# Batch 1's causal q and k projections: one whole copy out of PSUM by ScalarE or VectorE in turn, and the high and low halves made by GpSimd

## The chip, the cores and the metric

The kernel runs on 1 core of one Trainium2 chip. The metric is the device time of one launch in microseconds (us), as the median of several runs.

## The reference, cut to what matters

The network is a gated stack of four blocks on `x` (2 batches x 512 tokens x 128): a cross-attention (L0), a quantised feed-forward, a second attention block (L1) and a last feed-forward. The change lies in the first attention of L1, the causal self-attention `a1` with 16 heads of 32 dimensions:

```python
xn = _ln(x, lnx_g, lnx_b)
yn = _ln(y, lny_g, lny_b)
q = jnp.einsum('bsc,hcd->bhsd', xn, wq)
k = jnp.einsum('btc,hcd->bhtd', yn, wk)
v = jnp.einsum('btc,hcd->bhtd', yn, wv)
a = jax.nn.softmax(jnp.einsum('bhsd,bhtd->bhst', q, k) * D ** (-0.5), axis=-1)
if causal:
    mask = (jnp.arange(t)[None, :] > jnp.arange(s)[:, None]).astype(a.dtype)
    a = a * mask
o = jnp.einsum('bhst,bhtd->bhsd', a, v)
```

## The kernel before

All engines run programs written out by hand, tied by counting semaphores. The causal attention is a loop over 32 heads n (16 of batch 0, then 16 of batch 1), with two more turns to drain it. For each head TensorE makes four 128x512 tiles of scores in banks S0 to S3 (`scores`, L688), VectorE takes each row's maximum (L1621), ScalarE writes the exponentials to `pring` (L1224), GpSimd masks the diagonal block of each tile (L988), and TensorE transposes the ten blocks below the diagonal in three pieces (L444). ScalarE (L1208) and VectorE (L1593) copy the pieces to `arena`. Every four heads TensorE multiplies with the values (L724), GpSimd spreads the inverse row sums (`rdx`, L996) and VectorE normalises (L1613). TensorE's order in turn n is: scores (n,0) and (n,1), pieces 0 and 1 of head n-1, in every fourth turn a part of the values, scores (n,2) and (n,3), piece 2 of head n-1, then values or projections.

The scores are computed in the fp32r type with operands split in a high and a low half: the 128 rows of a stacked operand hold, for one head, (high, low) combinations of 32 rows each, so that one matmul sums all products. The halves are made per projection. There are 16 projections m, four (q, k, q, k) for each set t of eight heads: m is q when even and k when odd, and t = m // 4. A projection is one 128x512 matmul into a bank (L674). Before the change each is read out of PSUM twice: ScalarE writes the high half (`high_half`, L1182), VectorE subtracts it from the bank for the low half (`low_half`, L1566) and counts `lo_ready`. m = 0 to 3 come ahead of the loop, m = 4 to 7 in turns 1 and 3. The projections m = 8 to 15, those of batch 1, are issued in turns 6, 8, ..., 20 and read out in turns 7, 9, ..., 21.

Once the four projections of a set are complete, SyncE's queue copies them to the stacks by DMA (L863), four DMAs of 256 KB for each pair of heads j:

```python
sp.wait_ge(lo_ready, 4 * t + 4)
stack_up(t, j, 0, 2, stacked[j])
```

TensorE waits for `stacked[j]` at the first head of each pair. So the set t = 2 is asked for first by head 16 and t = 3 by head 24, and the projections that complete them are m = 11 (turn 13) and m = 15 (turn 21). ScalarE and VectorE take up these projections at fixed places of their own order: ScalarE between the second and third exponential of the turn, VectorE at its end, behind the copies of the pieces. `hid` holds the halves of the set t = 0 early in the loop and later the normalised output of each group of four heads; SyncE has read set 0 out of it long before the first projection of batch 1.

Of the kernel before, what the change touches and what calls it, by code (L numbers as in the profile page):

```python
# [39 lines left out]
NT = 4  # L40
# [42 lines left out]
def build(nc, x, ctx_in, w64, w128, wf0, wa1, wa2, wa2kv, wf1, rows, cols, out):  # L83
    with ExitStack() as st:
# [3 lines left out]
        def sem(name):  # L88
            return st.enter_context(nc.semaphore(name))
# [99 lines left out]
        def bank(res):  # L189
            return ps[:, BANKS[res], :]  # L190
# [39 lines left out]
        f0_done = sem("f0_done")  # L230
        hi_ready = sem("hi_ready")
        lo_ready = sem("lo_ready")
        stacked = [sem(f"stacked{j}") for j in range(HG)]
        first_stack = [sem(f"first_stack{e}") for e in range(2)]
        V_act, V_dve = sem("V_act"), sem("V_dve")
# [15 lines left out]
        def claim(pe, res, key, read_by=None, filled_by=None):  # L251

            if res in last:
                pe.wait_ge(*last[res])
            if read_by is None:
                frees[res] += 1
                read_by = (bank_free[res], frees[res])
            if filled_by is None:
                fulls[res] += 1
                filled_by = (bank_full[res], fulls[res])  # L260
            where[key], filled_when[key], read_when[key], last[res] = res, filled_by, read_by, read_by
# [131 lines left out]
        def projection(m):  # L393

            return "qk"[m % 2], m // 2 % 2, m // 4

        def next_projections(n):

            if n in (0, 2):
                return [(4 + n, "B"), (5 + n, "A")]  # L400
            return [(5 + n // 2, "B")] if n % 2 == 0 and 6 <= n <= 20 else []

        def part(name, t):
            return all_sides[t][:, ("qh", "ql", "kh", "kl").index(name), :, :]

        def halves_free(eng, m):

            if projection(m)[2] == 3:
                for j in range(HG):
                    eng.wait_ge(stacked[j], stack_count(1, j))  # L410

        def stack_count(t, j):

            return 16 * 4 * (t if j == 0 else t + 1)
# [25 lines left out]
        def _(pe):  # L440
# [223 lines left out]
            def project(m, res):  # L664

                which, e, t = projection(m)
                b, g = t // 2, 2 * (t % 2) + e
                if which == "q":
                    pe.wait_ge(xnT_ready, nthT("a1", b))
                else:  # L670
                    pe.wait_ge(ynT_ready, b + 1)
                w, src = (wa1_sb[:, 0, :], xnT) if which == "q" else (wa1_sb[:, 1, :], ynT)
                claim(pe, res, ("qk", m), read_by=(lo_ready, m + 1))
                filled(pe.matmul(bank(res), w[:, g * P:(g + 1) * P], src[:, b, :], start=True, stop=True), ("qk", m))  # L674

            def scores(n, i):
# [214 lines left out]
        def _(pool):  # L891
# [88 lines left out]
            power("a1", batches=[0])  # L980
            power("ln1", batches=[1])

            for n in range(NHB):
                for i in range(NT):

                    pool.wait_ge(exp1_done, NT * n + i + 1)
                    blk = pring[:, n % 2, i, i * P:(i + 1) * P]
                    pool.affine_select(out=blk, in_=blk, compare_op=ALU.is_gt, fill=0.0, base=0,  # L988
                                       pattern=[[1, P]], channel_multiplier=-1).then_inc(masked, 1)
                if n % HG == HG - 1:  # L990

                    k = n // HG
                    pool.wait_ge(rd1_ready, k + 1)
                    if k:
                        pool.wait_ge(RT_ready, k)
                    pool.tensor_copy(rdx[:, :, :, :], rd1[:, :, :].rearrange("p h t -> p t h").unsqueeze(3)  # L996
                                     .to_broadcast([P, NT, HG, D1])).then_inc(rdx_ready, 1)
                if n == 0:
                    power("a1", batches=[1])
# [14 lines left out]
        def _(act):  # L1014
# [162 lines left out]
            def high_half(m):  # L1177

                which, e, t = projection(m)
                halves_free(act, m)  # L1180
                res = await_bank(act, ("qk", m))
                act.activation(part(which + "h", t)[:, e, :], bank(res), ACT.Copy,  # L1182
                               scale=float(D1) ** -0.5 if which == "q" else 1.0).then_inc(hi_ready, 1)
# [31 lines left out]
            for n in range(NHB + 2):  # L1215
                if 1 <= n <= NHB:
                    pt_copy(n - 1, 0)
                if value_tile(n - 1) and value_tile(n - 1) % 2 == 0:
                    copy_values(value_tile(n - 1))
                for u in range(2):  # L1220
                    if n < NHB:
                        for i in range(2 * u, 2 * u + 2):
                            act.wait_ge(nm1_ready, NT * n + i + 1)
                            release(act.activation(pring[:, n % 2, i, :], bank(f"S{i}"), ACT.Exp,  # L1224
                                                   bias=nm1[:, n % 8, i:i + 1], accum_out=den1[:, n % 8, i:i + 1]),
                                    ("s1", n, i))
                    if u == 0 and 1 <= n <= NHB and n % 2 == 0:
                        pt_copy(n - 1, 2)
                    if u == 0:
                        for m, _ in next_projections(n - 1):  # L1230
                            high_half(m)
                if n == 0:
                    copy_values(2)
                if n >= HG and n % HG == 1:
                    sums_across(n // HG - 1)
                if n == 5:
                    a1_evac(1)
# [25 lines left out]
        def _(dve):  # L1263
# [295 lines left out]
            def low_half(m):  # L1559

                which, e, t = projection(m)
                scale = float(D1) ** -0.5 if which == "q" else 1.0
                dve.wait_ge(hi_ready, m + 1)
                halves_free(dve, m)
                res = await_bank(dve, ("qk", m))
                ins = dve.scalar_tensor_tensor(part(which + "l", t)[:, e, :], bank(res), scale,  # L1566
                                               part(which + "h", t)[:, e, :].bitcast(F32), ALU.mult, ALU.subtract)
                release(ins, ("qk", m))
# [34 lines left out]
            def normalise(k):  # L1603

                dve.wait_ge(RT_ready, k + 1)
                if k == 0:

                    for e in range(2):
                        dve.wait_ge(first_stack[e], 16 * 4)
                    for j in range(1, HG):  # L1610
                        dve.wait_ge(stacked[j], stack_count(0, j))
                await_bank(dve, ("o1", k))
                release(dve.tensor_tensor(hid[:, k // NG, k % NG, :], bank("A"), RT[:, :], ALU.mult),  # L1613
                        ("o1", k))

            for n in range(NHB + 2):
                for u in range(2):
                    if n < NHB:
                        for i in range(2 * u, 2 * u + 2):
                            await_bank(dve, ("s1", n, i))  # L1620
                            dve.tensor_reduce(nm1[:, n % 8, i:i + 1], bank(f"S{i}"), AX.X, ALU.max,  # L1621
                                              negate=True).then_inc(nm1_ready, 1)
                    if 1 <= n <= NHB and (u == 0 or n % 2):
                        pt_copy(n - 1, 1 + u)
                    if u == 0 and HG <= n <= NHB and n % HG == 0:
                        inverse_sums(n // HG - 1)
                    if u == 0 and value_tile(n - 1) and value_tile(n - 1) % 2:
                        copy_values(value_tile(n - 1))
                for m, _ in next_projections(n - 1):
                    low_half(m)  # L1630
                if n == 0:
                    copy_values(3)
                    ln_stats("a1", 1, x1)
                if n == 2:
                    ln_norm("a1", 1, x1)
                if n >= HG and n < NHB and n % HG == 3:
                    normalise(n // HG - 1)
                if n == NHB:

                    for j in range(HG):  # L1640
                        dve.wait_ge(stacked[j], stack_count(3, j))
                    for b in range(NB):
                        did(dve.tensor_tensor(xb[:, b, :, :], x1[:, b, :, :], row4("a1_li1_b"), ALU.add))
                    settle()

                    add_to_xb(0, "li1")
                    ln_stats("a1f", 0, xo)
                if n == NHB + 1:
                    normalise(NGRP - 1)
# [122 lines left out]
```

## Time and profile before

| | us |
|---|---|
| median of 3 runs | 397.04 (395.81 to 398.46) |
| the profiled execution's own time | 393.52 |
| its span, from the first to the last instruction | 391.5 |
| VectorE busy in the span | 288.1 |
| ScalarE busy | 269.5 |
| GpSimd busy | 121.9 |

The span is the time between the first and the last instruction of the profiled execution, 2.0 us shorter than its time. The causal loop runs from about 117 to 251 us of it. The mean granted clock of TensorE was 0.952 of full speed.

### The profile page before, as it was taken

The page shows a single profiled execution, that of the slowest core. Times are in us where ns is not written, and L with a number is a line of the kernel's source. Part 1 is how long each engine was busy: PE and PEld are TensorE (multiplying, and loading weights), DVE is VectorE, ACT ScalarE, POOL GpSimd, SP SyncE. Part 2 cuts the span into 40 slices and gives each one's busy share as a digit, 9 for nine tenths or more (in the row PEclk, how much of TensorE's full clock was granted, in tenths as well). Part 3 has the DMA queues.
Part 4 walks back from the last instruction along what each step waited for, and adds up shares of the span by engine and source line. Part 5 has one row for each costly group of instructions (what it writes and reads, how often), then busy time and mean ns, then how long its engine had stood idle before and what let it go on. Part 6 is the DMA issues. An engine that isn't in the chain of part 4 may idle for free.

```text
span 391.5 us, 6859 instructions
## 1 busy us (share of the span) xinstructions
PE 327.2 (84%) x2134; PEld 232.9 (59%) x2134; DVE 288.1 (74%) x740; ACT 269.5 (69%) x953; POOL 121.9 (31%) x227
## 2 busy tenths in 40 slices
PE   4889998636478879898998899988957999987796
PEld 4868987413225545565655555765644788764556
DVE  0777779578869976898989989646585987945515
ACT  2478897656447997989989899516217888754060
POOL 1327574147413231332323333211112533421200
PEclk9999999966579998999999999999996999999999
DMA  6800000000039799105941984000000000000001
GB/s 215 339 3 1 2 3 0 0 1 3 0 71 214 149 202 199 28 2 120 210 102 39 211 183 163 2 2 0 2 1 0 3 2 0 3 0 0 2 0 54
DMA packets 6907, 24.74 MB, mean 63 GB/s; under 512 B 1451, under 2 KB 1528, under 8 KB 6136
## 3 DMA queue, kind: packets, MB, share of 16 engines
q1 hardware_dynamic: 6872, 24.31, 25.8%
q8 instruction: 17, 0.28, 0.3%
q14 instruction: 18, 0.15, 0.1%
HBM read 7.00 MB, written 0.52 MB: 19 GB/s over the span
## 4 chain that ended last, share of the span: by engine, by line
PE 46%; DVE 21%; ACT 17%; DMA 5%; issue 5%; SPq 3%; POOL 1%; DVEq 0%; ACTq 0%
PE ps L444 8%; ACT pring L1224 7%; PE ps L541 7%; PE ps L561 7%; PE ps L618 5%; PE ps L601 5%; DVE nm L1621 4%; PE ps L470 3%; SPq L863 3%; PE ps L724 3%; ACT arena L1100 3%; DVE xn L1302 3%; DMA stack<-sides 3%; PE ps L688 2%; ACT arena L1208 2%
## 5 line engine op out<-in xcount | busy, mean ns | idle before, releaser
L1621 DVE TENSOR_REDUCE nm<-ps 128x1 f32<-128x512 f32 x128 | 81.4, 680 | 16.0 <-PE ps L688 15.9
L1224 ACT ACTIVATE pring<-ps,nm 128x512 f32<-128x512 f32 x128 | 88.7, 721 | 4.3 <-DVE nm L1621 4.2
L1100 ACT ACTIVATE arena<-ps,nmx 128x77 f32<-128x77 f32 x256 | 79.1, 342 | 15.3 <-DVE nmx L1393 15.0
L988 POOL TENSOR_SCALAR_AFFINE_SELECT pring<-pring 128x128 f32<-128x128 f32 x128 | 37.1, 293 | 82.8 <-ACT pring L1224 82.8
L688 PE MATMUL ps<-stack 128*128 128x512 f32 x128 | 54.8, 490 | 6.7 <-DMA stack<-hid 3.4
L1100 ACT ACTIVATION_READ_ACCUMULATOR arena<-ps,nmx 128x1 f32 x256 | 57.1, 223 | 0.0
L953 POOL TENSOR_TENSOR arena<-arena,rden 128x616 f32<-128x616 f32 x32 | 39.2, 1224 | 52.9 <-DVE rden L1402 52.9
L444 PE MATMUL ps<-ident,pring 128*128 128x128 f32 x320 | 47.1, 277 | 7.2 <-ACT arena L1208 5.6
L444 PEld LDWEIGHTS ps<-ident,pring 128*128 128x128 f32 x320 | 37.0, 141 | 21.1 <-POOL pring L988 9.8
L561 PEld LDWEIGHTS ps<-arena 128*128 128x128 f32 x320 | 38.9, 191 | 13.2 <-DVE arena L1409 11.8
L944 POOL TENSOR_TENSOR rstd<-var,minus_half 128x4 f32<-128x4 f32 x18 | 18.4, 1022 | 89.5 <-DVE var L1295 89.5
L561 PE MATMUL ps<-arena 128*128 128x128 f32 x320 | 42.2, 279 | 4.8 <-DVE arena L1409 4.8
L541 PE MATMUL ps<-arena,xnT 128*128 128x320 f32 x128 | 42.7, 459 | 1.9 <-ACT xnT L1036 1.1
L688 PEld LDWEIGHTS ps<-stack 128*128 128x128 f32 x128 | 22.2, 191 | 28.3 <-ACT pring L1224 17.4
L1409 DVE COPY arena<-ps 128x384 f32<-128x384 f32 x64 | 28.0, 478 | 11.1 <-PE ps L444 10.9
L1208 ACT ACTIVATE arena<-ps 128x512 f32<-128x512 f32 (+1 forms) x48 | 28.4, 592 | 8.7 <-PE ps L444 8.7
L1393 DVE TENSOR_REDUCE nmx<-ps 128x8 f32<-128x616 f32 x32 | 25.5, 798 | 11.6 <-PE ps L541 11.1
L1224 ACT ACTIVATION_READ_ACCUMULATOR pring<-ps,nm 128x1 f32 x128 | 30.7, 240 | 0.0
L444 PE MATMUL ps<-ident,arena 128*128 128x128 f32 x200 | 27.7, 273 | 1.9 <-POOL arena L953 0.8
L541 PEld LDWEIGHTS ps<-arena,xnT 128*128 128x128 f32 x128 | 23.2, 201 | 10.0 <-issue 3.3
L1593 DVE COPY arena<-ps 128x384 f32<-128x384 f32 x48 | 26.3, 549 | 0.3 <-PE ps L444 0.2
L1126 ACT ACTIVATE hid<-ps,cols_sb 128x512 f32<-128x512 f32 x24 | 16.0, 685 | 13.0 <-PE ps L601 12.8
(146 smaller groups left out, 517.6 us busy)
## 6 DMA issues: line engine op xcount, KB each, us to landing
stack<-sides SPq DMA_DIRECT2D x32, 256.0 KB, 4.9
stack<-arena SPq DMA_DIRECT2D x16, 256.0 KB, 5.0
stack<-hid SPq DMA_DIRECT2D x12, 256.0 KB, 5.1
wa_sb<-in_wa SPq DMA_DIRECT2D x1, 1536.0 KB, 13.6
early<-in_w SPq DMA_DIRECT2D x2, 512.0 KB, 7.2
stack<-hid SPq DMA_DIRECT2D x8, 128.0 KB, 2.5
arena<-in_wa SPq DMA_DIRECT2D x1, 1024.0 KB, 4.8
pring<-in_wf SPq DMA_DIRECT2D x1, 768.0 KB, 9.7
```

What stands on the lines that cost most here:

```text
L444: m = pe.transpose(bank(res)[0:width, t * parts:(t + 1) * parts], src(t), ident[0:parts, 0:parts])
L541: m = pe.matmul(bank(res)[:, 0:4 * HS], xnT[:, b, t * P:(t + 1) * P], FK[:, b, c0:c0 + 4 * HS], start=True, stop=True)
L561: m = pe.matmul(bank(res)[:, t * P:(t + 1) * P], PTc[:, j % 4, k, :], VO[:, b, half * (NCH // 2) + k, :], start=(half == 0 and k == 0), st ...
L688: filled(pe.matmul(bank(f"S{i}"), stack[:, j, 0, e, i * P:(i + 1) * P], stack[:, j, 1, e, :], start=True, stop=True), ("s1", n, i))
L953: pool.tensor_tensor(pv, pv, rden[:, j % 4, :].unsqueeze(2).to_broadcast([P, 8, M]), ALU.mult).then_inc(pn_ready, 1)
L988: pool.affine_select(out=blk, in_=blk, compare_op=ALU.is_gt, fill=0.0, base=0, pattern=[[1, P]], channel_multiplier=-1).then_inc(masked, 1)
L1100: ins = act.activation(Pc[:, i % PC_SLOTS, h * HS:h * HS + M], bank(where[key])[:, h % 4 * HS:h % 4 * HS + M], ACT.Exp, bias=nmx[:, i % 4, ...
L1208: release(act.activation(pt_piece(n, piece), src, ACT.Copy), key)
L1224: release(act.activation(pring[:, n % 2, i, :], bank(f"S{i}"), ACT.Exp, bias=nm1[:, n % 8, i:i + 1], accum_out=den1[:, n % 8, i:i + 1]), ( ...
L1409: release(dve.tensor_copy(PTc[:, j % 4, k0:k1, :].rearrange("p k n -> p (k n)"), bank(res)[:, 0:(k1 - k0) * P]), key)
L1593: release(dve.tensor_copy(pt_piece(n, piece), src), key)
L1621: dve.tensor_reduce(nm1[:, n % 8, i:i + 1], bank(f"S{i}"), AX.X, ALU.max, negate=True).then_inc(nm1_ready, 1)
```

## The change

For m = 8 to 15, one engine reads the bank, once: ScalarE for q (with the scale), VectorE for k. It writes the whole projection to one of two free quarters of `hid` and counts `whole_ready`, which also frees the bank. GpSimd then makes both halves from there, `tensor_copy` for the high one (f32 to fp32r) and `tensor_tensor` with a subtraction for the low one, behind the four masks of the turn, and counts `lo_ready`. The writers wait before they overwrite a quarter of `hid` until the halves made from it are complete, and `normalise` of group 6 waits for all of them, since it writes to the same quarter.

```diff
+        def whole(m):
+            return hid[:, 1, 2 + m % 2, :]
+
+        def whole_free(eng, m):
+            if m == EARLY + m % 2:
+                for e in range(2):
+                    eng.wait_ge(first_stack[e], 16 * 4)
+                for j in range(1, HG):
+                    eng.wait_ge(stacked[j], stack_count(0, j))
+            else:
+                eng.wait_ge(lo_ready, m - 1)
...
-                claim(pe, res, ("qk", m), read_by=(lo_ready, m + 1))
+                claim(pe, res, ("qk", m), read_by=(lo_ready, m + 1) if m < EARLY else (whole_ready, m - EARLY + 1))
...
+            def late_halves(m):
+                which, e, t = projection(m)
+                high = part(which + "h", t)[:, e, :]
+                pool.wait_ge(whole_ready, m - EARLY + 1)
+                halves_free(pool, m)
+                pool.tensor_copy(high, whole(m)).then_inc(late_hi, 1)
+                pool.wait_ge(late_hi, m - EARLY + 1)
+                pool.tensor_tensor(part(which + "l", t)[:, e, :], whole(m), high.bitcast(F32), ALU.subtract)\
+                    .then_inc(lo_ready, 1)
...
+                for m, _ in next_projections(n - 1):
+                    if m >= EARLY:
+                        late_halves(m)
...
                         for m, _ in next_projections(n - 1):
-                            high_half(m)
+                            if m < EARLY:
+                                high_half(m)
+                            elif projection(m)[0] == "q":
+                                whole_free(act, m)
+                                res = await_bank(act, ("qk", m))
+                                release(act.activation(whole(m), bank(res), ACT.Copy, scale=float(D1) ** -0.5),
+                                        ("qk", m))
...
+                if k == NGRP - 2:
+                    dve.wait_ge(lo_ready, 4 * NT)
...
                 for m, _ in next_projections(n - 1):
-                    low_half(m)
+                    if m < EARLY:
+                        low_half(m)
+                    elif projection(m)[0] == "k":
+                        whole_free(dve, m)
+                        res = await_bank(dve, ("qk", m))
+                        release(dve.tensor_copy(whole(m), bank(res)), ("qk", m))
```

`EARLY` is 8 (2 * NT). The pieces of the diff belong, from the top, to the helpers shared by all engines, TensorE's `project`, GpSimd's program (`late_halves` and the loop, behind the masks of head n), ScalarE's loop, and VectorE's `normalise` and loop.

## Rows read from the trace of the kernel before

**Rows 1.** The page: busy time of each engine and its share of the span.

```profile
PE 327.2 (84%) x2134; PEld 232.9 (59%) x2134; DVE 288.1 (74%) x740; ACT 269.5 (69%) x953; POOL 121.9 (31%) x227
```

**Rows 2.** Groups of instructions, 150 to 215 us: busy us, mean ns, idle before.

```profile
L1566 DVE SCALAR_TENSOR_TENSOR arena<-ps,arena 128x512 fp32r<-128x512 f32 x4 | 2.7, 684 | 0.3 <-ACT arena L1182 0.3
L1573 DVE COPY early<-ps 128x512 f32<-128x512 f32 x2 | 1.4, 681 | 0.0
```

**Rows 3.** Timeline of DVE and ACT, end of turn 7: start, us, instruction, [idle before].

```profile
153.28 0.68 DVE L1566 SCALAR_TENSOR_TENSOR arena<-ps,arena 128x512 fp32r<-128x512 f32 x1
153.88 0.68 DVE L1613 TENSOR_TENSOR hid<-ps,xn 128x512 f32<-128x512 f32 x1
...
154.27 0.60 ACT L1208 ACTIVATE arena<-ps 128x512 f32<-128x512 f32 x1 [0.44 <-PE ps L444]
155.20 0.69 ACT L1224 ACTIVATE pring<-ps,nm 128x512 f32<-128x512 f32 x1 [0.33 <-DVE nm L1621]
```

**Rows 4.** Chain that ended last, 115 to 255 us: start, us, what.

```profile
214.41 5.12 DMA stack<-sides
```

**Rows 5.** Timeline of TensorE and VectorE: head 24's first scores, turn 21's low half.

```profile
211.60 0.68 DVE L1566 SCALAR_TENSOR_TENSOR sides<-ps,sides 128x512 fp32r<-128x512 f32 x1
...
219.67 0.70 PE L688 MATMUL ps<-stack 128*128 128x512 f32 x2 [0.84 <-DMA stack<-sides]
```

**Rows 6.** Timeline of SyncE's queue and TensorE: set 2 and head 16.

```profile
179.09 0.58 SPq L863 DMA_DIRECT2D stack<-arena  x1
...
181.13 2.60 SPq L863 DMA_DIRECT2D stack<-arena  x2
...
186.34 0.73 PE L688 MATMUL ps<-stack 128*128 128x512 f32 x2
```

**Rows 7.** DMA issues between 182 and 183.3 us: count, KB each, median us to landing.

```profile
stack<-arena SPq DMA_DIRECT2D x2, 256.0 KB, 4.9
```

**Rows 8.** Timeline of ACT and DVE, turn 9.

```profile
160.58 0.63 ACT L1182 ACTIVATE arena<-ps 128x512 fp32r<-128x512 f32 x1
161.06 0.73 ACT L1224 ACTIVATE pring<-ps,nm 128x512 f32<-128x512 f32 x1
...
161.24 0.69 DVE L1566 SCALAR_TENSOR_TENSOR arena<-ps,arena 128x512 fp32r<-128x512 f32 x1 [0.31 <-ACT arena L1182]
```

**Rows 9.** Timeline of POOL: masks of turn 21 and the rdx copy of turn 7.

```profile
156.45 0.61 POOL L996 COPY xn<-rd 128x512 f32<-128x512 f32 x1 [2.25 <-DVE rd L1601]
...
212.28 0.29 POOL L988 TENSOR_SCALAR_AFFINE_SELECT pring<-pring 128x128 f32<-128x128 f32 x1 [0.38 <-ACT pring L1224]
```

**Rows 10.** Groups of POOL's instructions, whole span.

```profile
L935 POOL TENSOR_TENSOR r<-r,bo_tg 128x512 f32<-128x512 f32 x2 | 2.5, 1272 | 0.0
...
L977 POOL TENSOR_SCALAR hid<-hid 128x512 bf16<-128x512 f32 x8 | 12.1, 1517 | 8.0 <-ACT hid L1171 8.0
...
L919 POOL TENSOR_SCALAR pring<-pring,winv 128x512 f32<-128x512 f32 x3 | 2.1, 692 | 0.0
```

**Rows 11.** Timeline of POOL and DVE at the end of the loop.

```profile
250.43 1.64 DVE L1643 TENSOR_TENSOR sides<-x,rows_sb 128x512 f32<-128x512 f32 x2
...
250.57 0.94 POOL L996 COPY xn<-rd 128x512 f32<-128x512 f32 x1 [0.72 <-DVE rd L1601]
```

**Rows 12.** Timeline of TensorE and ScalarE, turns 6 to 7 and 10 to 11.

```profile
145.13 0.52 PE L444 MATMUL ps<-ident,pring 128*128 128x128 f32 x3 [1.91 <-ACT arena L1208]
...
150.57 0.68 ACT L1224 ACTIVATE pring<-ps,nm 128x512 f32<-128x512 f32 x1
...
163.66 0.52 PE L444 MATMUL ps<-ident,pring 128*128 128x128 f32 x3 [0.57 <-ACT arena L1208]
...
167.45 0.68 ACT L1224 ACTIVATE pring<-ps,nm 128x512 f32<-128x512 f32 x1
```

**Rows 13.** Windows: us, busy of PE, PEld, DVE, ACT, POOL, PEclk, DMA share, GB/s.

```profile
146.00:148.00 2.00, 2.00 (x11) 0.84 (x3) 0.00 (x0) 2.00 (x7) 0.60 (x3) 0.60 0.95 223
...
116.00:117.00 1.00, 0.00 (x0) 0.00 (x0) 0.00 (x0) 0.09 (x1) 0.00 (x0) 1.00 0.92 201
```

More of the change, by code:

```diff
@@ L232, in build @@
         lo_ready = sem("lo_ready")
+        whole_ready, late_hi = sem("whole_ready"), sem("late_hi")
         stacked = [sem(f"stacked{j}") for j in range(HG)]
@@ L404, in part @@
             return all_sides[t][:, ("qh", "ql", "kh", "kl").index(name), :, :]
+        EARLY = 2 * NT
+        def whole(m):
[8 more added lines that the diff above has]
+                eng.wait_ge(lo_ready, m - 1)
         def halves_free(eng, m):
```

## Prediction

> **What bounds the kernel now.** I read the page's engine shares first [rows 1]: no engine is full over the whole span, VectorE comes nearest among those the change touches, and GpSimd has room. So the totals decide nothing, and the causal loop (117 to 251 us) must be read by its waits. In the chain that ended last the loop passes from ScalarE to VectorE and TensorE and back in every turn, and at two places it goes through the stacking DMAs. Next the groups by line [rows 2]: VectorE's low half takes 0.68 us, and VectorE's copy of the values, the nearest thing to the new copy of k (128x512 out of PSUM), takes 0.68 too. Instructions of one engine overlap a little, so what one really takes of its engine is the distance to the next start: 0.60 us for the low half (153.28 to 153.88) [rows 3].
>
> Then I follow one set to its heads. Set 3 is complete when the low half that starts at 211.60 ends, 212.28. SyncE issues the four DMAs of the first pair; the last of them, from 214.41, takes 5.12 us [rows 4] and lands at 219.53. Head 24's first scores start at 219.67, after 0.84 us in which TensorE waited for just that DMA [rows 5]. So the end of m = 15 sets the start of head 24 today, 7.39 us later, with no slack at all. Set 2 is nearly as tight. Its DMAs start at 179.09, the fourth at 181.13 [rows 6]; with the 4.9 us from issue to landing that DMAs issued about there take [rows 7] it lands at about 186.0. Head 16's first scores start at 186.34 behind other work of TensorE, so the slack is about 0.3 us, an estimate from those rows.
>
> **What the change takes away.** A ScalarE copy of a bank takes 0.48 us of its engine (160.58 to 161.06) [rows 8]. For q (m = 8, 10, 12, 14) VectorE loses 0.60 us. At the end of these turns ScalarE waits for a maximum of the next head: its copy of piece 0 starts at 154.27 and would let the exponential start 0.48 us later, at 154.75, but this starts at 155.20 [rows 3]. So the gain is bounded by 0.45; I take 0.43, four times. The same pattern stands in turns 11, 15 and 19. For k (m = 9, 11, 13, 15) ScalarE loses the high half, 0.48 us, and it is ScalarE that is back to back there; VectorE also loses a wait of 0.31 us for the high half [rows 8], so the next maxima keep up, and its whole copy costs what the low half did [rows 2]. The gain is 0.48, four times. The sum of all eight is 4 x 0.43 + 4 x 0.48 = 3.64 us. A bank freed by one reader, up to 1 us earlier, gains nothing: the next projection into it is two turns away.
>
> **What it adds.** GpSimd gets eight copies and eight subtractions. The nearest rows for 128x512 are a copy of 0.61 us [rows 9] and a two-input operation of 1.27 us [rows 10]: 1.88 us for each projection, 15 us in all beside the 121.9 us it is busy. Neither row writes fp32r. A subtraction that writes bf16 takes 1.52 us where the f32 form of that operation takes 0.69, a factor of 2.2 [rows 10]; so the two-input one lies between 1.27 and 2.8 us. I take 1.27, because fp32r has the width of f32. The halves stand behind the masks of the turn. In turn 21 VectorE ends the whole copy at about 212.28 but the last mask runs from 212.28 to 212.57 [rows 9]; it moves with the rest. With about 0.06 us between the two dependent instructions, lo_ready for m = 15 comes 0.22 + 0.61 + 0.06 + 1.27 = 2.16 us later than the low half ended before. I call this delay D. Its bounds are 1.88 (no masks ahead, no gap) and 3.7.
>
> What is queued behind the halves on GpSimd: the masks of the next head and, in turns 7, 11, 15 and 19, the rdx copy. The rdx copy waited 2.25 us for VectorE [rows 9], so the halves fit ahead of it. In the other turns, as 9, the next head's mask comes some 0.7 us later than before, and the transposes want it only about 1.5 us after it was ready before. Cost nothing; with a slow subtraction of 2.8 us this cover is gone and each such turn may lose up to 0.8 us. The waits for a free quarter of `hid` and the one in `normalise` of group 6 (at 249 us, 35 us behind m = 15) are met long before.
>
> Might GpSimd and VectorE slow each other? Beside VectorE's maxima the rdx copy takes 0.61 us [rows 9]; beside VectorE's addition of two SBUF tensors it takes 0.94 [rows 11]. So I add nothing in the loop, where every large VectorE instruction reads PSUM. The Trainium skill (SBUF — State Buffer, "SBUF: two separate sides") says that the two share a pair of ports as an exclusive lock, held for a whole instruction, against VectorE instructions with two SBUF inputs or in a 2-port mode; by that rule, too, the loop's VectorE work stays outside it, and were it inside, each half could wait up to 0.68 us and D would be 3.5.
>
> **The sum.** Head 16: m = 11 is complete D later, less the gains of m = 8, 9 and 10, 0.43 + 0.48 + 0.43 = 1.34. The last DMA lands at 186.0 + 2.16 - 1.34 = 186.8 and the scores start at 186.96, 0.62 us later than before, after a wait of some 2.2 us on TensorE. Of the 0.62, the 0.43 of m = 12 comes back behind it (ScalarE's copy of piece 0 no longer waits for a maximum), so the turn ends 0.2 us late: all gains up to there are lost. From there m = 13 and 14 gain 0.48 + 0.43 = 0.91, the gain of m = 15 falls into the second wait, and m = 15 is complete at -0.91 + 0.2 + 2.16 = +1.4 us against before. Since head 24 started at the landing already, it and all behind it are late by just that. In terms of D it is 2D - 2.9: the delay is paid twice. The profiled execution goes from 393.52 to 394.9 us (its span to 392.9), and the median, by the same step, from 397.04 to 398.4. The forecast is 398.4; with D at 1.88 it is 397.9, with 0.2 us of error in each slack about 399.
>
> **The rivals.**
> (a) TensorE's clock falls after a wait. After a wait of 1.91 us at 143.2 [rows 12] the window from 146 to 148 shows a granted clock of 0.60, so most of it at 1.2 GHz instead of 2.4 [rows 13]. From the transposes of piece 2 to the exponential of the next turn it then takes 5.44 us (145.13 to 150.57), against 3.79 for the same steps four turns later (163.66 to 167.45) [rows 12]: 1.65 us. Against it: around 116 us, with no matmul in a whole microsecond, the clock stayed at 1.00 [rows 13]. The new waits are about 2.2 us (head 16) and 3 us (head 24). One fall gives 400.1, two give 401.7. The Trainium skill (TensorE: Matmul & The Clock Gate, Part 1) says that the half rate is the default which activity lifts, so that waits for DMAs in a kernel may bring it back; by that the second wait would cost the 1.65.
> (b) GpSimd's subtraction into fp32r takes the slow path: D = 3.6, 2D - 2.9 = 4.3, 401.3 us; the masks' lost cover or the clock add 1 to 2. It would decide from about D = 3.4. Nothing in the trace shows an fp32r write by GpSimd.
> (c) The other side: my reading of what head 16 and 24 wait for is wrong, or the DMAs land sooner, and no wait replaces the removed work: 397.04 - 3.64 = 393.4. For it speaks that ScalarE's chain is full in most turns; against it, the 0.84 us of waiting for that very DMA [rows 5].
> (d) Only head 24 waits, since the slack at head 16 is larger than the 0.3 us I worked out: gains of m = 8 to 14, 3.16, against one D of 2.16: 396.0.
>
> **How the numbers follow.** Forecast 0.42; (a) 0.20; (b) 0.16; (c) 0.10; (d) 0.12. The range from 394.5 to 402.0 leaves out (c) and the upper part of (b). About 1%, 4.0 us, is what a measurement of this kernel can tell from no change. Slower by over that, above 401.0, are most of (b), the double fall of (a): 0.17. Faster, under 393.1, is a part of (c): 0.03. The rest, 0.80, is within 1%.
>
> **What would show it.** In the profile after: GpSimd copies of 0.61 and subtractions of 1.27 us; ScalarE's copies out of the projection banks down from eight to four in the loop's second part; TensorE waiting for the stacking DMAs of set 2 for about 2 us ahead of head 16 and of set 3 for about 3 us ahead of head 24; the distance from m = 15's completion to head 24 unchanged at 7.4 us. It would be wrong if the subtraction takes over 2 us, if the granted clock falls near 190 or 224 us, or if no DMA wait stands ahead of head 16.

## The result: 1.4% slower, two waits of 2.3 and 3.3 us in front of heads 16 and 24

| | before | change |
|---|---|---|
| median of 4 runs, us | 397.03 (395.81 to 398.46) | 400.62 (398.42 to 402.64) |
| profiled execution, its span | 393.52, 391.5 | 402.64, 400.7 |
| mean granted clock | 0.952 | 0.940 |

The ratio is 1.0137, with a 95% interval of 1.0087 to 1.0187: 3.6 us where 1.4 were forecast. Here and below a ratio leaves out the executions that took over 1.5% longer than the fastest of the same kernel (four of ten in e2; three of ten in e8, with its traced one), while a median is over all of them. The page of the changed kernel, for [rows 1]:

```profile
PE 331.8 (83%) x2134; PEld 236.8 (59%) x2134; DVE 285.8 (71%) x736; ACT 267.7 (67%) x949; POOL 136.1 (34%) x243
```

VectorE and ScalarE are busy for 4.1 us less together, GpSimd for 14.2 us more. The groups of the changed kernel by line and shape (busy us, mean ns of one, idle before), the first three from 150 to 185 us, then two over the loop:

```profile
L1008 POOL TENSOR_TENSOR sides<-hid,sides 128x512 fp32r<-128x512 f32 x4 | 5.1, 1274 | 0.3
L1008 POOL TENSOR_TENSOR arena<-hid,arena 128x512 fp32r<-128x512 f32 x4 | 5.1, 1272 | 0.3
L1006 POOL CAST arena<-hid 128x512 fp32r<-128x512 f32 x4 | 2.4, 611 | 0.0
L1674 DVE COPY hid<-ps 128x512 f32<-128x512 f32 x4 | 2.7, 680 | 0.0
L1267 ACT ACTIVATE hid<-ps 128x512 f32<-128x512 f32 x4 | 2.4, 604 | 0.0
```

So each instruction costs what [rows 9, 10] and [rows 2] gave. GpSimd's timeline (start, us, instruction, [idle before]) shows them in place: turn 7 with the rdx copy behind, then turn 21; the last row is turn 24's last mask.

```profile
155.83 0.29 POOL L1016 TENSOR_SCALAR_AFFINE_SELECT pring<-pring 128x128 f32<-128x128 f32 x1 [0.37 <-ACT pring L1255]
156.07 0.61 POOL L1006 CAST arena<-hid 128x512 fp32r<-128x512 f32 x1
156.77 1.27 POOL L1008 TENSOR_TENSOR arena<-hid,arena 128x512 fp32r<-128x512 f32 x1
157.98 0.61 POOL L1027 COPY xn<-rd 128x512 f32<-128x512 f32 x1
...
216.97 0.61 POOL L1006 CAST sides<-hid 128x512 fp32r<-128x512 f32 x1 [0.18 <-issue]
217.66 1.28 POOL L1008 TENSOR_TENSOR sides<-hid,sides 128x512 fp32r<-128x512 f32 x1
...
231.59 0.29 POOL L1016 TENSOR_SCALAR_AFFINE_SELECT pring<-pring 128x128 f32<-128x128 f32 x1 [0.38 <-ACT pring L1255]
```

SyncE's queue and TensorE, the answers to [rows 5, 6]:

```profile
182.55 19.17 SPq L880 DMA_DIRECT2D stack<-arena  x16
...
189.97 1.19 PE L705 MATMUL ps<-stack 128*128 128x512 f32 x2 [2.28 <-DMA stack<-arena]
...
219.01 3.40 SPq L880 DMA_DIRECT2D stack<-sides  x4
...
226.33 0.70 PE L705 MATMUL ps<-stack 128*128 128x512 f32 x2 [3.28 <-DMA stack<-sides]
```

The subtraction that ends at 218.94 releases the DMA at 219.01, and head 24 starts 7.32 us behind that, as before (212.35 to 219.67). VectorE's copies of m = 11 and m = 15 end at 180.38 and 216.61 in this trace, the subtractions at 182.48 and 218.94, so D is 2.10 and 2.33 us; the second has the 0.18 us of idle time behind the last mask in it, which the row of 216.97 shows. Head 16 now waits too, where it stood behind other work before [rows 6].

**A measure that leaves other stages out.** The spans differ by 9.2 us, but 1.9 of them lie before turn 7's last mask and 2.2 behind the loop. Both stages change from trace to trace whatever the kernel: turn 7 takes 5.74 to 5.80 us in some and 4.14 to 4.16 in others, and from the last head's last mask to the end of the span it is 141.9 us in the trace of before, 145.6 in that of experiment e1 and 142.3 in that of e9. In turn 7 the difference goes with the granted clock, before (first row, most of it at 1.2 GHz) and in e1 (second, 2.4 GHz):

```profile
146.00:150.00 4.00, 4.00 (x18) 2.31 (x11) 1.10 (x2) 2.04 (x7) 0.89 (x4) 0.57 1.03 227
146.00:150.00 4.00, 4.00 (x30) 1.87 (x28) 1.60 (x3) 3.61 (x11) 1.18 (x4) 1.00 0.99 219
```

Yet TensorE had waited alike ahead of it in both, 1.91 us before [rows 12] and 1.90 in e1:

```profile
145.77 0.52 PE L470 MATMUL ps<-ident,pring 128*128 128x128 f32 x3 [1.90 <-ACT arena L1250]
```

Behind the loop it goes the other way for these two: from 368 to 376 us the clock is 1.00 before and 0.59 in e1. I therefore compare the stretch from the start of turn 7's last mask to that of turn 24's, which holds all the edits; the rows of GpSimd give both ends (155.83 and 231.59 above, so 75.76 us; before, 153.90 and 224.56, so 70.66). Experiment e5 ran the same change again. In the tables every time but the stretch and the waits is counted from turn 7's last mask; "turns 8 to 15" ends at turn 15's last mask.

| | turns 8 to 15 | set 2's first DMA | head 16 | set 3's first DMA | head 24 | stretch | TensorE's waits for a stacking DMA |
|---|---|---|---|---|---|---|---|
| before | 33.27 | 25.19 | 32.44 | 58.45 | 65.77 | 70.66 | 0, 0.84 |
| change | 32.63 | 26.72 | 34.14 | 63.18 | 70.50 | 75.76 | 2.28, 3.28 |
| change again (e5) | 32.58 | 26.68 | 34.15 | 61.86 | 69.16 | 74.05 | 2.33, 3.26 |

The two traces of the change agree up to head 16. Then the first one loses 1.7 us against the second, most of it in the windows where its granted clock is low. Windows of the first trace (us, busy of PE, PEld, DVE, ACT, POOL, PEclk, DMA share, GB/s):

```profile
184.00:188.00 4.00, 3.69 (x45) 2.16 (x43) 3.54 (x7) 3.60 (x11) 1.09 (x4) 1.00 0.98 200
188.00:192.00 4.00, 2.03 (x7) 1.76 (x8) 1.75 (x3) 0.39 (x2) 2.20 (x4) 0.72 1.04 213
192.00:196.00 4.00, 4.00 (x18) 2.68 (x17) 2.20 (x6) 3.65 (x10) 1.62 (x5) 0.86 0.96 214
224.00:228.00 4.00, 1.67 (x10) 1.56 (x11) 1.16 (x2) 0.43 (x1) 0.06 (x1) 0.91 0.96 199
228.00:232.00 4.00, 4.00 (x17) 2.98 (x16) 3.80 (x9) 3.80 (x12) 1.68 (x5) 0.66 1.01 223
```

Head 16 waited from about 187.7 to 189.97, and the clock has a mean of 0.72 in the window from 188 to 192, so a part of it ran at 1.2 GHz instead of 2.4; the same follows the wait ahead of 226.33 (0.66). The same two stretches of e5's trace, behind waits as long:

```profile
188.00:192.00 4.00, 4.00 (x19) 2.52 (x20) 3.05 (x6) 2.90 (x9) 1.66 (x4) 1.00 1.00 200
...
224.00:228.00 4.00, 4.00 (x19) 3.05 (x18) 3.68 (x8) 3.88 (x11) 1.56 (x5) 0.57 0.99 218
```

At head 16 its clock stayed at 1.00; behind head 24 it fell too.

### The profile page after: what moved, and what is told of

Same layout as the page of the kernel before. It is cut to its first block, busy times and chain, and to the rows that moved or that the text cites. A ratio compares the mean times of both kernels' runs of the same rounds, so it can differ in the third digit from the quotient of the medians.

```text
span 400.7 us, 6863 instructions
## 1 busy us (share of the span) xinstructions
PE 331.8 (83%) x2134; PEld 236.8 (59%) x2134; DVE 285.8 (71%) x736; ACT 267.7 (67%) x949; POOL 136.1 (34%) x243
## 4 chain that ended last, share of the span: by engine, by line
PE 52%; DVE 19%; ACT 16%; issue 5%; DMA 4%; POOL 2%; SPq 1%; DVEq 0%; ACTq 0%; POOLq 0%
PE ps L461 9%; PE ps L558 7%; PE ps L578 6%; ACT pring L1255 6%; PE ps L635 5%; PE ps L618 5%; PE ps L705 4%; PE ps L741 3%; DVE nm L1660 3%; PE ps L691 3%; PE ps L487 3%; ACT arena L1131 3%; DVE xn L1339 2%; PE ps L508 2%; ACT arena L1239 2%
## 5 line engine op out<-in xcount | busy, mean ns | idle before, releaser
L705 PE MATMUL ps<-stack 128*128 128x512 f32 x128 | 57.3, 514 | 10.5 <-DMA stack<-sides 3.3
L461 PE MATMUL ps<-ident,pring 128*128 128x128 f32 x320 | 49.3, 286 | 6.7 <-ACT arena L1239 5.4
L461 PEld LDWEIGHTS ps<-ident,pring 128*128 128x128 f32 x320 | 38.9, 147 | 21.4 <-POOL pring L1016 9.1
L705 PEld LDWEIGHTS ps<-stack 128*128 128x128 f32 x128 | 23.3, 204 | 31.6 <-issue 17.7
L1255 ACT ACTIVATION_READ_ACCUMULATOR pring<-ps,nm 128x1 f32 x128 | 29.8, 232 | 0.0
```

Source lines behind the costliest of these rows:

```text
L461: m = pe.transpose(bank(res)[0:width, t * parts:(t + 1) * parts], src(t), ident[0:parts, 0:parts])
L705: filled(pe.matmul(bank(f"S{i}"), stack[:, j, 0, e, i * P:(i + 1) * P], stack[:, j, 1, e, :], start=True, stop=True), ("s1", n, i))
```

## The experiments

Two theories at first: the delay of the halves is paid twice, once for each set, through m = 11 and m = 15 alone; or the new work of GpSimd costs in every turn. The gains of q and k were open as well. In each diff `WHOLE` is the set of projections that take the new way; the others are read out as before. Where `lo_ready` is then counted by two engines, each of them also waits for the count of the projection before its own.

The expectations of e1 to e4 name a stretch from turn 6's first mask to head 24's first scores. It holds turn 7, and so what the clock did there: it is 73.95 us before and 72.49 in e1, which by itself would speak for theory G. But turn 7 takes 5.79 us before and 4.16 in e1, 1.63 less, and with these added e1 is at 74.1, as theory S had it. In e4, whose turn 7 takes 4.14, it is 76.28, and 77.9 in the same way (theory S: 78.2 without a fall). e2 has 76.87 (77.4) and e3 73.03 (73.0), both with a turn 7 as long as before's. The tables keep to the stretch that starts behind turn 7.

**e1 and e2: q alone, k alone.**

```diff
-                    if m < EARLY:
+                    if m not in WHOLE:
```

This is cut to one of the places where the change asks for m. `WHOLE` is `[8, 10, 12, 14]` in e1 and `[9, 11, 13, 15]` in e2.

> Only the four q projections (m = 8, 10, 12, 14) go by one whole copy and GpSimd; k (m = 9, 11, 13, 15), among them the two that complete a set, are read out as before. Measure: the stretch from turn 6's first mask to head 24's first scores, 73.95 us in the trace of before and 78.63 in that of the change. Theory S (the loss is GpSimd's later completion of a set, paid as waits for the stacking DMAs; the removed VectorE work of q gains nothing, as TensorE is back to back there): 73.9 to 74.1 us, no wait of over 1 us for a stacking DMA at head 16 or 24, total within 0.3 us of before. Theory G (the forecast's: each q gains 0.43): 72.2 us. Theory M (what costs is GpSimd's work ahead of the masks and the rdx copy): 75.5 us or more, total about 1.8 us above before.

> Only the four k projections go by one whole copy and GpSimd; q as before. Theory S: nearly all of the loss is here: 78.3 to 79 us for the stretch if the clock falls behind head 16's wait, about 77.4 if not; waits for the DMAs of some 2.3 us ahead of head 16 and 3.3 ahead of head 24; total 3 to 4 us above before. Theory G: 1.7 us longer than the change itself, 80.3. Theory M: half of the loss, 76.3.

**e3 and e4: all but the last of each set, the last alone.** The same edit, with `WHOLE = [8, 9, 10, 12, 13, 14]` in e3 and `[11, 15]` in e4.

> The change, but the two projections that complete a set, m = 11 and m = 15, are read out as before by ScalarE and VectorE. Theory S: no added DMA wait, the gains of m = 9 and 13 stay, 2 x 0.48: the stretch 73.0 us, total about 1 us below before. Theory M: three quarters of the GpSimd work is still there, 77.4 us. Theory G: 71.3 us.

> Only m = 11 and m = 15 go by the whole copy and GpSimd. Theory S: the whole loss, without the gains of m = 9 and 13: 79.2 to 79.6 us for the stretch with a fall of the clock behind head 16's wait (78.2 without), total 4 to 5 us above before. Theory M: a quarter of the loss, 75.1 us.

| | turns 8 to 15 | set 2's first DMA | head 16 | set 3's first DMA | head 24 | stretch | waits | median, ratio to before |
|---|---|---|---|---|---|---|---|---|
| e1, q | 33.10 | 25.09 | 32.72 | 58.62 | 65.94 | 70.84 | 0.39, 0.95 | 396.98, 1.0042 [1.0014, 1.0070] |
| e2, k | 32.68 | 26.80 | 33.92 | 61.41 | 68.71 | 73.61 | 2.00, 3.04 | 398.87, 1.0056 [1.0026, 1.0085] |
| e3, all but the last | 32.61 | 24.62 | 32.19 | 57.57 | 64.89 | 69.79 | 0.34, 0.96 | 394.17, 0.9956 [0.9929, 0.9984] |
| e4, the last alone | 33.18 | 27.29 | 34.42 | 62.43 | 69.75 | 74.97 | 2.00, 3.06 | 399.73, 1.0100 [1.0052, 1.0148] |

The delay is paid through the last projection of each set: with m = 11 and 15 as before, the same change is 0.4% faster than before; those two alone make it 1.0% slower. Four executions of e2 took 402.27 to 404.60 us at mean granted clocks of 0.926 to 0.931, the other six 396.13 to 400.06 at 0.938 to 0.952. TensorE in e3 and in e2 at heads 16 and 24:

```profile
187.63 0.70 PE L714 MATMUL ps<-stack 128*128 128x512 f32 x2 [0.34 <-DMA stack<-arena]
...
220.33 0.70 PE L714 MATMUL ps<-stack 128*128 128x512 f32 x2 [0.96 <-DMA stack<-sides]
```

```profile
188.52 0.70 PE L714 MATMUL ps<-stack 128*128 128x512 f32 x2 [2.00 <-DMA stack<-arena]
...
223.31 0.70 PE L714 MATMUL ps<-stack 128*128 128x512 f32 x2 [3.04 <-DMA stack<-sides]
```

e1 shows that q gains next to nothing: 0.17 us in turns 8 to 15. But its median is 1.8 us above before, with an interval that leaves out 1, where its stretch is only 0.18 us longer and the expectation was a total within 0.3 us of before. In its trace the part behind the loop is 3.7 us longer than before's, with the low clock from 368 to 376; whether that is the rest of the median, and whether it comes by chance, is not shown. And e3 against before gives all gains ahead of set 2: its first DMA goes out 0.57 us sooner (25.19 - 24.62), where the forecast had 1.34.

**e5: the change again**, beside e6 to e8 on one chip.

> The changed kernel itself, on the chip and beside the runs of the following. The stretch from turn 7's last mask to turn 24's last mask is 70.66 us before and 75.76 in the first trace of the change, of which 1.65 us are laid to the granted clock that fell behind head 16's wait. All theories: 75.8 with such a fall, 74.1 without, total 3 to 5 us above before.

Its median is 399.76, ratio 1.0104 [1.0048, 1.0160]; its trace is in the first table. Between e3 and e5 only m = 11 and 15 differ, so D follows from them: 26.68 - 24.62 = 2.06 us at set 2, and from head 16 to set 3's first DMA 27.71 - 25.38 = 2.33.

**e6: a longer delay.** One more GpSimd copy of 0.61 us ahead of the halves of m = 11 and 15.

```diff
+                if m in (11, 15):
+                    pool.tensor_copy(RTX[:, :], whole(m))
```

> The change, with one more GpSimd copy of the whole (0.61 us, 0.7 with its gap) ahead of the halves of m = 11 and m = 15 alone; it leaves nothing else out. Theory S: paid once at each DMA wait: both waits 0.7 us longer (3.0 and 4.0 us), the stretch 1.4 us longer than the change's at the same clock (75.5 without a fall, 77.1 with one). If only one of the two waits binds: 0.7 longer. Theory M (GpSimd's time as such): 2 of 8 projections by a third longer, 0.3 us.

Set 2's first DMA goes out at 27.28, 0.60 us later than in e5, and head 16 starts at 34.54, 0.39 later, after a wait of 2.68 us (2.33 in e5; 3.0 were expected). So the longer delay reaches head 16, by less than its whole size. Here the clock fell in this trace and not in e5's, so that the second half of the test (stretch 78.76, median 402.61, ratio 1.0147 [1.0065, 1.0229]) can't be read as 2 x 0.61: it is inconclusive. Windows of e6 at the two waits:

```profile
188.00:192.00 4.00, 3.34 (x12) 2.77 (x12) 1.91 (x4) 1.26 (x4) 0.94 (x1) 0.50 0.99 200
...
228.00:232.00 4.00, 4.00 (x16) 3.44 (x15) 3.30 (x7) 2.95 (x8) 1.10 (x3) 0.50 0.99 219
```

**e7: matmuls that nobody reads fill the waits**, four ahead of head 16's scores and six ahead of head 24's.

```diff
+                if n in (16, 24):
+                    pe.wait_ge(*last["B"])
+                    for _ in range({16: 4, 24: 6}[n]):
+                        pe.matmul(bank("B")[:, 0:256], wa1_sb[:, 0, 0:P], xnT[:, 1, 0:256], start=True, stop=True)
```

> The change, with unread matmuls on TensorE (128x256, f32) ahead of the waits for the stacking DMAs: 4 at head 16 and 6 at head 24, so that TensorE is busy through most of both waits; no result uses them. Theory C (the falls of the granted clock behind the new waits cost about 1.6 us each time they happen): granted clock 1.00 from 186 to 196 us in its trace, stretch 74.1 to 74.4 us, the median some 1 us below that of the change. If the clock is not a part of it: stretch and median as the change's, or later by what the matmuls overrun.

The same windows of e7, at 1.00:

```profile
188.00:192.00 4.00, 4.00 (x21) 2.52 (x20) 3.14 (x7) 3.74 (x11) 1.69 (x5) 1.00 1.00 221
...
224.00:228.00 4.00, 3.54 (x20) 2.45 (x19) 4.00 (x9) 4.00 (x12) 1.97 (x6) 1.00 1.00 221
```

The stretch is 73.87 us, close to e5's (74.05), since the DMAs are awaited all the same, but the median is 397.70, 2.1 us below e5's, with a ratio of 1.0063 [1.0025, 1.0102]. The interval overlaps that of e5, 1.0048 to 1.0160. For the clock as the reason speaks that seven of the ten executions of e7 have a mean granted clock of 0.952 or 0.953 and one of the four of e5, which with 398.28 us is also the fastest of them. So falls of the clock behind the waits are a part of the change's median, by the medians some 2 us, but the size is not settled. The Trainium skill (TensorE: Matmul & The Clock Gate, Part 1) calls the half rate the default that activity lifts; the rows agree that a stretch without matmuls may end in it, and e5's head 16 shows that it need not.

**e12: GpSimd's load elsewhere.** The same extra copy as in e6, in the six other projections.

```diff
+                if m not in (11, 15):
+                    pool.tensor_copy(RTX[:, :], whole(m))
```

> The change, with one more GpSimd copy of the whole ahead of the halves of m = 8, 9, 10, 12, 13 and 14, which complete no set. Theory S: turns 8 to 15 as in the change, 32.6 us, the stretch of turns 7 to 24 at 73.9 to 74.1 us at a full clock. Theory M (masks and the rdx copy wait behind the halves and hold up TensorE): 0.3 to 0.6 us more in each of those turns, 2 to 3.5 us on the stretch.

Stretch 73.82, turns 8 to 15 in 32.64, waits of 2.23 and 3.03 us: nothing is lost (one execution, 396.91). The cover that the forecast named for the masks holds, with 0.6 us more on it.

**e10 and e11: why q gains so little.** TensorE is made lighter: the value projections of batch 1 have 64 columns instead of 512 (the other columns of the values are left out), in e10 on the kernel before and in e11 on e1, one execution of each.

```diff
+                cols = 64 if t >= NT else HID
```

> Before, with the projections of the values of batch 1 (one each in turns 8, 12, 16, 20) narrowed from 512 to 64 columns, so that some 0.9 us of TensorE's work is gone from each of these turns; the other columns of those values are left out and are not what the reference has. It is the base for e11. All theories: turns 8 to 15 take 33.27 us as before or less; that number is read against e11's.

> e1 (only the q projections by one whole copy and GpSimd), with the same columns of the values of batch 1 left out as in e10. With TensorE's full work q gained 0.17 us in turns 8 to 15 (33.27 to 33.10). Theory P (VectorE's 0.60 us per q gain nothing since TensorE is back to back through turns 8 and 12): now turns 8 to 15 are 0.5 to 0.9 us shorter than in e10. If something else eats the gain (GpSimd's masks behind the halves, ScalarE): 0.2 us or less, as before.

Without the change the lighter TensorE is worth nothing: e10's turns 8 to 15 take 33.32, before 33.27. With q read once they take 32.37 in e11: 0.95 us for the two q of these turns, where the full TensorE left 0.17. VectorE in turn 7 to 8 of e1, then of e11:

```profile
154.74 1.22 DVE L1673 TENSOR_REDUCE nm<-ps 128x1 f32<-128x512 f32 x2
156.53 1.29 DVE L1673 TENSOR_REDUCE nm<-ps 128x1 f32<-128x512 f32 x2 [0.57 <-PE ps L714]
```

```profile
155.48 2.44 DVE L1674 TENSOR_REDUCE nm<-ps 128x1 f32<-128x512 f32 x4
```

VectorE saves its 0.60 us and waits 0.57 of them for the next scores. TensorE shows why: from before (first fence) to e1 (second) its instructions move by 0.99 us, which is what turn 7's last mask moved (153.90 to 152.91), and they touch each other, in both:

```profile
154.32 0.71 PE L688 MATMUL ps<-stack 128*128 128x512 f32 x2
155.01 0.52 PE L444 MATMUL ps<-ident,pring 128*128 128x128 f32 x3
155.37 1.02 PE L674 MATMUL ps<-ynT,wa_sb 128*128 128x512 f32 x2
156.23 1.02 PE L747 MATMUL ps<-wa_sb,ynT 128*128 128x512 f32 x2
156.69 1.02 PE L688 MATMUL ps<-stack 128*128 128x512 f32 x2
```

```profile
153.33 0.71 PE L714 MATMUL ps<-stack 128*128 128x512 f32 x2
154.02 0.52 PE L470 MATMUL ps<-ident,pring 128*128 128x128 f32 x3
154.38 1.02 PE L700 MATMUL ps<-ynT,wa_sb 128*128 128x512 f32 x2
155.24 1.02 PE L773 MATMUL ps<-wa_sb,ynT 128*128 128x512 f32 x2
155.70 1.02 PE L714 MATMUL ps<-stack 128*128 128x512 f32 x2
```

By turns: turn 8 becomes 0.48 us shorter (4.58 to 4.10) and turn 9 gets 0.37 longer (4.13 to 4.50).

**e8 and e9: a whole copy in time.** If the delay is what costs, the last projection of a set must come sooner. e8 issues m = 11 and 15 one turn earlier (11 and 19 instead of 12 and 20); e9 keeps the issue and lets VectorE and GpSimd read k out in the turn of its issue.

```diff
+            issued = {6: 8, 8: 9, 10: 10, 11: 11, 14: 12, 16: 13, 18: 14, 19: 15}   # e8: turn: m
...
+        def read_out_in(n):                                                        # e9
+            soon = [m for m, _ in next_projections(n) if m in WHOLE and m % 2]
+            return [m for m, _ in next_projections(n - 1) if m not in WHOLE or m % 2 == 0] + soon
```

> The change, but m = 11 and m = 15 are issued in turns 11 and 19 instead of 12 and 20, so each set is complete one turn (4 us) sooner; the bank is free by then because ScalarE alone reads m = 10 and 14. Theory S: no wait for stacking DMAs at heads 16 and 24, and the 0.84 us that before waits at head 24 goes too: stretch 68.7 to 69.3 us, total about 1.5 us below before. Theory M: as the change, within 0.5 us of 74.1.

> The change, but the k projections (m = 9, 11, 13, 15) are read out by VectorE at the end of the turn in which they are issued (8, 12, 16, 20) instead of the next, and GpSimd's halves follow in that turn; TensorE's order is as in the change. Each set is complete about 4 us sooner. Theory S: no wait for stacking DMAs at heads 16 and 24, not even before's 0.84 us; from e3's stretch of 69.79 us that takes 0.96 and 0.34: 68.5 us, median about 2.5 us below before. If what costs in the change is not the time at which a set is complete: the stretch stays at 73.9 or above.

| | turns 8 to 15 | set 2's first DMA | head 16 | set 3's first DMA | head 24 | stretch | waits | median, ratio to before |
|---|---|---|---|---|---|---|---|---|
| e8 | 33.13 | 23.56 | 32.30 | 56.66 | 64.53 | 69.44 | 0, 0 | 392.65, 0.9927 [0.9892, 0.9961] |
| e9 | 32.55 | 22.65 | 31.73 | 55.21 | 63.43 | 68.35 | 0, 0 | 393.14, 0.9958 [0.9931, 0.9985] |

Both beat the kernel before, and both waits are gone. The median of e8 is 2.5 us below before (about 1.5 were expected), that of e9 1.5 (about 2.5). Which is the better one the medians don't settle; e9 has the shorter stretch, 2.31 us less than before, while in e8 the projection stands in front of head 12's scores and turns 12 and 13 take 8.62 us instead of 8.12. ScalarE in turn 12 of e8, held up by TensorE:

```profile
173.57 0.60 ACT L1251 ACTIVATE arena<-ps 128x512 f32<-128x512 f32 x1 [1.32 <-PE ps L471]
```

In e9 VectorE's copy of m = 11 starts one turn sooner and the DMAs go out 9.1 us ahead of the scores:

```profile
171.89 0.68 DVE L1692 COPY hid<-ps 128x512 f32<-128x512 f32 x1
```

```profile
175.32 19.64 SPq L894 DMA_DIRECT2D stack<-arena  x16
...
184.40 0.73 PE L719 MATMUL ps<-stack 128*128 128x512 f32 x2
```

## Why the prediction missed the size

**What held.** The direction, and the mechanism: two waits for the stacking DMAs, forecast as some 2.2 and 3 us, measured as 2.28 and 3.28; the distance from set 3's completion to head 24 unchanged; instructions of 0.61 and 1.27 us; D forecast as 2.16, measured as 2.06 and 2.33, paid twice (e3, e4). The rdx copy and the masks were covered (e12). The measured time lies in the range given. That the wait at head 16 had the size forecast is in part luck: the forecast had m = 11's gain of 0.48 bring TensorE there sooner, and it did next to nothing (counted from turn 7's last mask, TensorE is ready at 31.82 in e5 and at 31.85 in e3), and it had a slack shorten the wait that the traces don't show.

**The step that failed** is the one under "What the change takes away", that q gains "0.43, four times" and k "0.48, four times". The forecast took 1.34 us off ahead of set 2 and 1.34 (0.43 + 0.91) between head 16 and set 3; the runs show 0.57 and 0.63. That is 1.5 of the 2.0 us by which head 24 is later than forecast. I followed ScalarE's idle time to VectorE's maximum and stopped there. One engine further on, TensorE is back to back in turn 8, so the maxima can't come sooner, and turn 9 takes the gain back: 0.11 of 0.43 is left for m = 8 in e1, 0.10 for m = 10 (turns 12 and 13). e11, with TensorE lighter, shows the gain that I had forecast, 0.95 for two: this cause is shown. For k, m = 9 gave its 0.48 in e2 (turn 9 falls from 4.13 to 3.65), but m = 11 only 0.10 (turn 13, 3.65 to 3.54), and none beside q (turn 13 takes 4.02 in e1 and in the change). There TensorE waits for VectorE's copy of the values; that this bounds the turn is read from the row below (e2's TensorE, 0.46 us idle, as before) and was not isolated.

```profile
177.10 0.63 PE L470 MATMUL ps<-ident,xn 128*128 128x128 f32 x4 [0.46 <-DVE early L1623]
```

**The second term off** is the slack at head 16. I took 0.34 us (scores at 186.34 behind a landing at 186.0). From the first DMA to the scores it took 7.25 before. In the traces that waited for the landing it took from 7.12 (e2) to 7.63 (e1), with 7.47 in e5 and 7.57 in e3, so this distance varies by half a microsecond and its reason stays open. The 7.05 that the forecast used (186.0 + 0.14 - 179.09) is below all of them and 0.42 below e5's; against before, 0.22 of it shows in the sum. So a slack of 0.34 us was not there to count on.

The sum again, with e5's trace, whose clock stayed at 1.00 from before turn 7 up to head 24: at set 2 2.06 - 0.57 = +1.49 (forecast +0.82), with the 0.22 just named +1.71 at head 16 (forecast +0.62), then 2.33 - 0.63 = 1.70 more by set 3 (26.01 us from head 16 to its first DMA before, 25.38 in e3), so +3.41, and +3.39 at head 24 (forecast +1.4). "All gains up to there are lost" was right; there was less to set against the delay. The mechanism stands, and the formula 2D - 2.9 should have been 2D less about 1. The 2.0 us between the two sums are 1.5 of gains, 0.4 of the distance at head 16 and 0.1 of D.

**The rivals.** (a) came true beside the forecast's mechanism. Where the clock fell, turns 16 and 17 took 11.75 us against 10.49 in e5, and turn 24 7.82 against 7.43 (e5's had fallen in part itself): 1.26 and 0.39, 1.7 together against 1.65 for each by [rows 12]. It comes in some executions and not in others, so it is a part of the median of the change. The median rose by 3.6 us in the first set and by 4.6 in e5's, and by 2.5 in e7. The late heads alone make 3.4 us of the stretch (e5); with falls of the clock on top in part of the executions, and stages outside the loop that vary by as much, a closer split of the median stays open. (b) is refuted: fp32r is written at 611 and 1272 ns. The Trainium skill (SBUF — State Buffer, "SBUF: two separate sides") gives the lock that VectorE shares with GpSimd to VectorE instructions with two SBUF inputs or in a 2-port mode; the loop's, which read PSUM, are neither, and these durations agree. (c) and (d) are refuted by the wait of 2.28 us at head 16.

## What to carry to other kernels

An engine with room is no free place for a step whose result is awaited: price the moved step at the moment its last result is waited for, here set complete, DMA, scores, 7.3 us, and once for each such set. A saving on one engine counts only as far as the next engines of the ring leave idle time in that very turn, so follow the wait round the whole ring before multiplying it by its count. If a moved step lengthens a chain, look for what the new form lets start sooner: reading k one turn earlier turned 1.0% slower into 0.4% faster.

## What was not expected of the hardware

A wait of TensorE of 2.3 us lowered its granted clock in one execution (0.72 in the window after it) and left it at 1.00 in another of the same kernel (2.33 us, e5), so a single trace can't tell whether a wait of this length carries that price. The same holds ahead of all that the change touches: behind waits of 1.91 and 1.90 us ahead of turn 7 the clock fell in the trace of before and not in that of e1, and turn 7 took 1.6 us longer where it fell. With unread matmuls in the waits the median was 2.1 us lower (e7, with intervals that overlap). Four DMAs of 256 KB from one SBUF tile to another, at some 200 GB/s, needed 7.1 to 7.6 us from the first issue to the scores that wait for the last at head 16, and 7.2 to 7.3 at head 24.
